# A fused graph layer and mixture of experts: six kept outputs instead of thirteen, and one pair's appends and first expert tile brought forward

## The edit

The number of kept outputs falls from 13 to 6, all of them added around the last pair; the seven places among the last expert tiles are gone, and those seven outputs are added at once, during the edge steps, like the others. For pair 22, the last one whose rows go through the sorted stage, the 16 appends to the queues are 1.25 steps apart instead of 2 (and the second node tile's begin 10 steps after the first's instead of 16), and its first expert tile, number 82 counted from 0, is planned 86 steps behind the pair's beat instead of 92. By the rules of the plan tile 82 so starts at step 1593 instead of 1599, tile 83 gets a regular place at step 1607 instead of the first of the three places around the last pair, tiles 84 to 86 take these three places, and the row of last tiles, one every 6 steps from step 1651, begins with tile 87 instead of tile 86.

```diff
+SOONER_MOE = 86
 LATE_MOE = 62
...
-HELD = 13
-IN_CHAIN = 6
+HELD = 6
...
-                at = max(at + MOE_EVERY, self.beat[q] + (FIRST_MOE if q < self.NS else LATE_MOE))
+                at = max(at + MOE_EVERY, self.beat[q] + (FIRST_MOE if q < self.NS - 1 else SOONER_MOE if q < self.NS else LATE_MOE))
...
-        first = self.SURE - (HELD - IN_CHAIN) * 2 - 1
-        self.held_beat = [last + 4 + 4 * n for n in range(IN_CHAIN)] + [self.spots[first + 2 * n].add + 0.5 for n in range(HELD - IN_CHAIN)]
+        self.held_beat = [last + 4 + 4 * n for n in range(HELD)]
...
-                            yield at + 47 + (16 * i + 2 * e)
+                            yield at + 47 + (10 * i + 1.25 * e if q == NS - 1 else 16 * i + 2 * e)
...
-                yield ET + 0.5 + k if k < IN_CHAIN else plan.beat[-1] + 12 + k
+                yield ET + 0.5 + k
```

## The program it belongs to

```python
msgs = v[src] * edge_weight[:, None]
agg = jax.ops.segment_sum(msgs, dst, num_segments=v.shape[0])
h = agg + epsilon * v
h = jax.nn.relu(_layer_norm(h @ w1.T + b1, g1, beta1))
h = jax.nn.relu(_layer_norm(h @ w2.T + b2, g2, beta2))
x = x + h
...
top_p, top_idx = jax.lax.top_k(softmax(xt @ Wr + br), 2)
weights = top_p / top_p.sum(axis=-1, keepdims=True)
h = jax.nn.gelu(jnp.einsum('end,edh->enh', xe, W1) + b1[:, None, :], approximate=False)
y = jnp.einsum('enh,ehd->end', h, W2) + b2[:, None, :]
out = (weights[:, :, None] * sel).sum(axis=1)
x = x + out
```

## The kernel as it stood

| what | value |
|---|---|
| median of 3 runs | 2425.91 us (2422.49 to 2429.69) |
| profiled execution, its own time | 2428.0 us |
| its span in the profile | 2426.2 us |
| TensorE busy | 2017.5 us (83%) |
| GpSimd busy | 1716.6 us (71%) |
| VectorE busy | 1307.3 us (54%) |
| ScalarE busy | 655.1 us (27%) |
| indirect gathers, L611 | x1596, mean 956 ns |
| indirect adds of tile outputs, L643 | x90, mean 1612 ns |
| indirect adds of kept outputs, L660 | x13, mean 1566 ns |
| last gather begins | 2200.68 us |

### Profiler output for the unedited kernel

The page is one execution under the profiler, slowest core; times in us unless marked ns, Lnnn a source line. Parts: engine busy times, 40 slices in busy tenths (PEclk is TensorE's granted clock), DMA queues, the critical chain, the costliest instruction groups (busy, mean ns, idle before and its releaser), DMA issues. The chain is left out here.

```text
span 2426.2 us, 41204 instructions
## 1 busy us (share of the span) xinstructions
PE 2017.5 (83%) x9940; PEld 1610.1 (66%) x9940; DVE 1307.3 (54%) x4875; ACT 655.1 (27%) x1588; POOL 1716.6 (71%) x1729
## 2 busy tenths in 40 slices
PE   1777678789898898889798897998888988898985
PEld 0444336477677777767576776776777877776874
DVE  7446446456556556546456556655646656555211
ACT  6101103023232332223132322322423422224331
POOL 3777777777777777777777777777777777774222
PEclk9778969799998899899899999999999999898997
DMA  9954555566766666676666776677685776676662
GB/s 332 326 166 121 154 160 154 174 206 196 219 193 197 208 197 205 194 216 195 186 197 194 208 209 203 204 227 208 191 243 156 235 199 189 199 218 203 199 170 52
DMA packets 229085, 479.47 MB, mean 198 GB/s; under 512 B 42736, under 2 KB 143984, under 8 KB 223088
## 3 DMA queue, kind: packets, MB, share of 16 engines
q0 software_dynamic: 92592, 225.96, 35.0%
q1 hardware_dynamic: 136256, 250.81, 31.6%
HBM read 427.50 MB, written 97.04 MB: 216 GB/s over the span
## 5 line engine op out<-in xcount | busy, mean ns | idle before, releaser
L611 POOL DMA_INDIRECT gathered<-normed_nodes,src_sb x1596 | 1525.9, 956 | 505.3 <-issue 446.1
L705 PE MATMUL window<-gathered,select 128*128 128x256 f32 x3224 | 983.0, 424 | 222.3 <-DMA gathered<-normed_nodes,src_sb 188.5
L949 DVE TENSOR_SCALAR select<-const,rel_sb,wgt_sb 128x128 f32<-128x128 f32 x1612 | 546.4, 366 | 813.7 <-PE window L705 771.8
L705 PEld LDWEIGHTS window<-gathered,select 128*128 128x128 f32 x3224 | 611.7, 208 | 458.1 <-issue 234.2
L801 PEld LDWEIGHTS up<-xt,w_now 128*128 128x128 f32 x3296 | 416.9, 202 | 60.7 <-ACT xt L543 51.3
L801 PE MATMUL up<-xt,w_now 128*128 128x128 f32 x3296 | 429.1, 287 | 28.4 <-ACT xt L543 28.1
L812 PE MATMUL down_bank<-w_all,hid_t 128*128 x1648 | 403.4, 389 | 24.0 <-DVE y_sb L1207 13.6
L812 PEld LDWEIGHTS down_bank<-w_all,hid_t 128*128 128x128 f32 x1648 | 314.6, 195 | 83.9 <-issue 42.3
L554 ACT ACTIVATE hid_t<-up,small 128x128 f32<-128x128 f32 x824 | 235.5, 370 | 288.5 <-PE up L801 281.8
L643 POOL DMA_INDIRECT out<-y_sb,goes_to x90 | 145.1, 1612 | 114.2 <-DMA out<-gathered,held_to 40.9
L543 ACT ACTIVATE xt<-xt_bank,small 128x128 f32<-128x128 f32 x206 | 83.5, 455 | 440.8 <-issue 257.6
(11 more groups left out here) (173 smaller groups left out, 1401.0 us busy)
## 6 DMA issues: line engine op xcount, KB each, us to landing
w_now<-expert_w SPq DMA_DIRECT2D x103, 1024.0 KB, 6.7
expert_queues<-sorted_rows SPq DMA_DIRECT2D x360, 130.0 KB
gathered<-normed_nodes,src_sb POOLq DMA_INDIRECT x1596
x_in<-expert_queues SPq DMA_DIRECT2D x103, 130.0 KB, 4.1
bias<-expert_b SPq DMA_DIRECT2D x103, 128.0 KB, 5.3
sorted_rows<-rows SPq DMA_DIRECT2D x45, 260.0 KB
w_all<-expert_w SPq DMA_DIRECT2D x8, 1024.0 KB, 16.6
w_all<-x SPq DMA_DIRECT2D x7, 896.0 KB, 14.2
```

The lines of the kernel that those rows point to most:

```text
L611: pool.indirect_dma_start(gathered[:, n % RING, :], None, x_scratch, bass.IndirectOffsetOnAxis(ap=src_sb[:, n:n + 1], axis=0)).then_inc(s_ ...
L705: nc.tensor.matmul(window[i % 2][:, 0:D], select[:, n % SELS, :], gathered[:, n % RING, :], start=(n % WINDOW == 0), stop=(n + 1 == edge_s ...
L949: dve.tensor_scalar(select[:, n % SELS, :], iota, rel_sb[:, n:n + 1], wgt_sb[:, n:n + 1], ALU.is_equal, ALU.mult).then_inc(s_select, 1)
```

## Timing with the edit

New time over old: 0.9979, so close to no change.

| | before | after |
|---|---|---|
| median of 18 runs | 2427.03 us (2421.11 to 2430.42) | 2421.96 us (2417.3 to 2426.4) |
| ratio, 95% interval | 1 | 0.9979 (0.9972 to 0.9985) |
| profiled execution, its own time | 2428.0 us | 2419.18 us |
| its span | 2426.2 us | 2417.3 us |

The change makes the kernel 5 us faster, a third of the 15 us that were forecast. The two profiled executions lie 8.9 us apart and the medians 5.1 us, so differences of a few microseconds between single traces carry no weight by themselves. The kernel before was timed again beside each series of experiments (medians 2428.98 us and 2427.06 us), and each ratio is to the runs of its own series.

A forecast was written before the change was run, and what follows sets the result against it. The prediction took GpSimd to set the pace in the edge steps and TensorE among the last tiles. Its terms, 13.5 - 23.2 - 7.5 + 4 - 2 = -15.2 us, gave 2411 us, range 2403 to 2419 us.

The forecast's parts named there:

- the term put at 0: Before tile 82's load: pair 22's closer appends should land ahead of it and cost nothing by themselves.
- The turns of the seven adds: GpSimd's edge steps: seven outputs no longer kept each take a 1.93 us turn, so the last gather comes 13.5 us later.
- The kept outputs gone from the last tiles: Add chain, tiles 86 to 102: without seven adds of kept outputs, 119.7 us instead of 142.9 us, -23.2 us.
- the end of the chain: Very end: the last tile has no successor's up product in front of its down product, perhaps -2 us.
- One tile out of the last row: Row of last tiles: one tile fewer, -7.5 us; an estimated 4 us come back around the last pair.
- The way to the other side: Last tiles: weight loads or a slower clock limit them at about 9 us each, giving 2428 us; slower had chance 0.03.

## Looking back

### Why the prediction got the direction and missed the size

The prediction was 2411 us (2403 to 2419 us) and the kernel takes 2421.96 us: faster, as forecast, but by 5 us and not by 15 us, and outside the range.

**The main cause.** The gain comes from the kept outputs: with only their number brought from 13 to 6, the kernel was 9.7 us faster. Most of what is missing from the forecast was lost to the closer appends of pair 22. Brought from 2 to 1.25 steps apart, these 16 appends of the pair's rows to the expert queues put five more of themselves ahead of the load of tile 81's rows in SyncE's order, and the load was issued 30.3 us after the first append instead of 20.3 us. TensorE reached tile 81's turn first and stood still, with the edge matmuls that follow in its order: 4.04 us in the trace of the whole change, 8.59 us and 9.04 us in those with the moves of pair 22 alone and with tile 82 back in its old place, and 0.20 us before. With the appends put back alone the ratio to before was 0.9948 (0.9935 to 0.9960) instead of 0.9979 (0.9972 to 0.9985): the closer appends cost 7.5 us. With the appends left close and only this one load planned ahead of their second half, the wait was gone and the ratio was 0.9956 (0.9939 to 0.9974).

**The step that failed.** The prediction held that the closer appends land ahead of tile 82's load and cost nothing by themselves. The first half held: tile 82's load waited 0.2 us for the appends to land. The second did not: the term put at 0 measured 7.5 us. The prediction looked at the consumer of these appends and not at what else waits in SyncE's order. The load of tile 81 is due at step 1569; the second half of the appends used to begin at step 1570 and now begins at step 1564. That could be read from the change itself. That the appends would not get done sooner could be read from the trace before, where they follow each other after 2.0 us whenever nothing stands between, while two steps give them 2.5 us and 1.25 steps only 1.56 us. The Trainium skill, "DMA: Bandwidth & Descriptors", section "Issuing engines are not separate DMA queues", says that issuing from several engines saves only the sequencer's own time for starting a DMA, which it calls usually small beside the DMA itself. Here it was not small: each append's DMA instruction is 0.55 us of SyncE's time, and with the two offsets that are loaded for it an append takes 2.0 us, where a load of tile rows of the same 130 KB took 4.1 us (median) from issue to landing. The Trainium skill says in the same page, section "Anatomy of one DMA — SWDGE (gpsimd) path", that a wait for a semaphore is made on the issuing sequencer ahead of dispatch. This trace agrees: SyncE waited 0.8 us ahead of the second half of the appends for the first half to land, and whatever stood behind, the load of tile 81's rows included, waited with it.

**The turns of the seven adds, forecast at +13.5 us.** Right in kind and size: in the five traces with the seven adds the last gather began 11.7 to 15.7 us later than before, 15.7 us in that of the whole change and 11.7 us with the fewer kept outputs alone. TensorE did not fall behind because of them: with the fewer kept outputs alone the last edge matmul ended 5.7 us after the last gather had begun, 4.5 us before the change.

**The kept outputs gone from the last tiles, forecast at -23.2 us, and the end of the chain, at -2 us.** Right. With the fewer kept outputs alone, tile 86's add to tile 102's took 2399.14 - 2282.59 = 116.55 us, where it was 142.9 us before: -26.3 us, against -25.2 us forecast. The first 15 of these 16 steps took 7.46 us each on average, and the last, with no up product of a successor, took 4.64 us, 2.8 us less. In the whole change the 15 steps from tile 87's add to tile 102's took 2406.07 - 2298.02 = 108.05 us, where they took 2415.10 - 2279.69 = 135.41 us. Over 100 us of this stretch TensorE was busy 100.00 us, against 89.96 us before. Together with the adds' turns the prediction had 13.5 - 23.2 - 2 = -11.7 us for this part; with the fewer kept outputs alone the kernel took 2417.86 us, ratio 0.9960 (0.9947 to 0.9973), -9.7 us.

**One tile out of the last row, forecast at -7.5 + 4 = -3.5 us.** Not contradicted, and not settled. With the old appends, the early place of tile 82 moved the ratio from 0.9960 to 0.9948, -2.9 us; with the closer appends it moved it from 0.9982 to 0.9979, -0.7 us. In both cases the two intervals overlap. The lag of TensorE at the end of the edge steps, from the start of the last gather to the end of the last edge matmul, grew from 5.7 to 9.8 us in the traces with the old appends, so a good part of the tile's 7.5 us may come back there.

**The way to the other side, put at 2428 us.** It did not come about: the last tiles ran at 7.5 us each, at a granted clock of 1.00. Its price does not follow from the prediction's own terms either: without the gain in the last tiles they give 2426 + 13.5 - 7.5 + 4 - 2 = 2434 us.

Taken one after the other, the steps are -9.7 us for the kept outputs, -2.9 us for tile 82's place and +7.5 us for the closer appends. They give the -5.1 us of the whole by construction, as each is the difference to the kernel one step earlier; in another order tile 82's place and the appends come out at -0.7 us and +5.3 us. The moves of pair 22, without the fewer kept outputs, made the kernel slower, 1.0026 (1.0015 to 1.0037).

The wait of tile 81 was 4 us in one trace and about 9 us in two others although its load was issued 30 to 32 us after the first append in all three. What differs is when TensorE came to the turn: 29.9 us after the first append in the trace with 4.04 us, where it had lost time on late gathers, and 24.1 and 27.0 us in the others. Why these gathers were late in that trace stays open.

### What to carry to other kernels

Before work on an in-order queue is moved or packed closer, list everything else that stands in that queue over the new and the old stretch, and look which load of a third party now falls behind it; its consumer decides whether the move is free. Compare the new spacing with the time that the issuing engine needs for one issue in the trace, the loading of offsets included, not with the transfer: where the engine already issues without a break, closer step numbers make nothing earlier and only let the work overtake other work. And where a chain of serialized adds shares its buffers with the producers, take from the end only as much as the chain can carry: seven adds put back into an earlier stretch made it 11.7 us longer in one trace and gave back 26.3 us at the end of the same trace.

### What the runs showed of the hardware

An append with two offsets from memory takes SyncE 2.0 us from issue to issue, though its DMA instruction shows only 0.55 us. In the whole change TensorE was granted its full clock (1.00) over 100 us of back-to-back products, where it was granted 0.97 in the same stretch with gaps before. And after a wait of 9.04 us, in the trace with tile 82 in its old place, TensorE was granted 0.50, the lower of its two levels, over the next 3.0 us, and six edge matmuls took 2.77 us there instead of 1.46 us.
